# Two accumulators instead of one for the expert adds of a mixture-of-experts layer

## The chip, the cores and the metric

The kernel runs on one core of a Trainium2 chip. The metric is the device time of one execution in microseconds, as the median of several runs. The engines are TensorE (PE, with its weight loads as PEld), VectorE (DVE), ScalarE (ACT), GpSimd (POOL) and SyncE (SP); SP and POOL here mostly issue transfers, which 16 DMA engines carry out.

## The reference

Two layers work on x, a tensor of 16 x 256 x 512 numbers (4096 tokens of 512). Only the last part concerns the change, a feed-forward layer of 64 routed experts, six to a token, with a shared expert beside them:

```
_, topk_idx = jax.lax.top_k(scores, TOPK)          # TOPK = 6 of E = 64
w = w / w.sum(-1, keepdims=True) * ROUTE_SCALE
x_disp = zeros((E, CAP, C)).at[flat_e, pos].set(x_flat[token_ids])   # CAP = 256 slots each
h_r = silu(g_r) * v_r                              # from x_disp @ w_up[e]
out_r = einsum('ech,ehd->ecd', h_r, w_down)
routed = (out_r[flat_e, pos_c] * w).sum(axis=1)    # six rows to a token
x = x + shared + routed
```

So each output row is the sum of the token's row of x, a shared expert's row and at most six rows, one from each expert that the token was sent to.

## The kernel before

The program is a row of stages, with a barrier of all engines between them. A stage is written as one stream of instructions for each engine; semaphores order them, and loops run over tiles of 128 tokens or over experts. The last four stages are those of the feed-forward layer.

**route** goes over the 32 tiles of 128 tokens (NT = 32). For each tile ACT writes the normed rows into one of two buffers (L1534), SP sends them to the tensor `xrows` in memory (L1468), TensorE and VectorE work out the shared expert and the places of the tokens, and SP sends the sum of x and the shared expert to the tensor `acc` in memory (L1470). ACT's third tile takes the first buffer again and so waits until the first tile's rows have left it. Ahead of that loop SP loads the weights and writes rows of zeros behind the last token of `xrows` and `acc` (L1463), for empty slots. POOL scatters the tokens' slots into a table (L1505).

**slot_tokens** turns that table into lists of token numbers on chip.

**experts** runs over the 64 experts, with two buffers for most things (the slot s is the expert's parity). For expert e POOL gathers its 256 rows of `xrows` by two indirect transfers (L1732), three experts ahead; SP loads the expert's weights (L1767, L1768); TensorE transposes the rows of the next expert (L1855), multiplies by the first weights (L1864) and by the second (L1872); between these come a tanh on ACT (L1780) and two products on DVE (L1817, L1819). ACT and DVE scale the result into the buffer `y` (L1786, L1828), and POOL adds it to `acc` in memory by two indirect transfers that accumulate (L1743). Consecutive experts share tokens, and the kernel keeps two adds that may touch the same row of `acc` from being in flight together: add(e) waits until add(e-1) has landed.

```
if type(e) is not int or e > 0:
    pool.wait_ge(added[1 - s], 32 * (i + s))
pool_carry(nc, pool, pad, carried, c)
```

The order on POOL is fixed by hand: gather(e + 3), add(e), gather(e + 4), add(e + 1), and so on with a small instruction (`pool_carry`, L1417) ahead of each. ACT and DVE, too, wait for add(e-2) before they write `y` of expert e.

**deliver** copies `acc` to the output, memory to memory, by 16 transfers of 512 KB on SP (L1898).

Of the kernel before, what the change touches and what calls it, by code (L numbers as in the profile page):

```python
# [16 lines left out]
F32 = mybir.dt.float32  # L17
BF16 = mybir.dt.bfloat16
I32 = mybir.dt.int32
ALU = mybir.AluOpType  # L20
# [3 lines left out]
P = 128  # L24
B, C, L = 16, 256, 512
CT, LT = C // P, L // P
NT = B * CT
# [78 lines left out]
def at(t, i):  # L106

    return t[:, bass.ds(i, 1), :].rearrange("p a n -> p (a n)")
# [1298 lines left out]
E1, TOPK, CAP = 64, 6, 256  # L1407
HE, HS = 64, 128
ST = CAP // P
# [4 lines left out]
def pool_carry(nc, pool, pad, carried, n):  # L1414

    pool.wait_ge(carried, n + 1)  # L1416
    nc.gpsimd.tensor_tensor(pad[:, 1:2], pad[:, 0:1], pad[:, 0:1], ALU.add).then_inc(carried, 1)  # L1417


def route(nc, a, X, shift, rstd, ident, xrows, acc, table):  # L1420

# [3 lines left out]
    with Stage(nc, "route") as st:  # L1427
        xn, xT = st.sb("xn", [P, 2, L]), st.sb("xT", [P, 2, LT, P])
        wg, wu, wd = st.sb("wg", [P, LT, E1]), st.sb("wu", [P, LT, 2 * HS]), st.sb("wd", [P, L])
        e, th = st.sb("e", [P, 2, E1]), st.sb("th", [P, 2, P])  # L1430
        sg, h = st.sb("sg", [P, P]), st.sb("h", [P, P])
        s, t8, rest = st.sb("s", [P, E1 + 2]), st.sb("t8", [P, 8]), st.sb("rest", [P, E1 + 2])
# [7 lines left out]
        none, nonei, zeros = st.sb("none", [E1, CAP, 2]), st.sb("nonei", [E1, CAP], I32), st.sb("zeros", [P, L])  # L1440
        pt, pz, pu = [st.ps(f"pt{i}", [P, LT, P]) for i in range(2)], [st.ps(f"pz{i}", [P, E1]) for i in range(2)], [st.ps(f"pu{i}", [P, 2, P]) for i in range(2)]
        po, pp = st.ps("po", [P, L]), st.ps("pp", [P, E1])
        S = {n: st.sem(n) for n in ("w_loaded made cleared none_done xn_done t_done t_out up_done e_done th_done h_done o_done x_done "
                                    "m_done place_done dve before_done target_ready x_out spare_out").split()}
        row_out, scattered = st.sems("row_out", 2), st.sems("scattered", 2)
        pad, hold, carried = st.sb("pad", [P, 2]), st.sb("hold", [P, 1]), st.sem("carried")
        block = st.block()
# [6 lines left out]
        @block.sync  # L1454
        def _(sp):
            sp.dma_start(wg[:, :, :], a["L1_ffn_w_gate"].rearrange("(k p) e -> p k e", p=P)).then_inc(S["w_loaded"], 16)
            sp.dma_start(wu[:, :, :], a["L1_ffn_w_shared_up"].rearrange("(k p) e -> p k e", p=P)).then_inc(S["w_loaded"], 16)
            sp.dma_start(wd[:, :], a["L1_ffn_w_shared_down"]).then_inc(S["w_loaded"], 16)
            sp.wait_ge(S["none_done"], 4)
            sp.dma_start(table[:, :].rearrange("(e c) a -> e c a", c=CAP), none[:, :, :]).then_inc(S["cleared"], 16)  # L1460
            for j in range(ST):
                for rows in (xrows, acc):
                    sp.dma_start(rows[(NT + j) * P:(NT + j + 1) * P, :], zeros[:, :]).then_inc(S["spare_out"], 16)  # L1463
            with sp.Fori(0, NT // 2) as i:
                for slot in range(2):
                    n = 2 * i + slot
                    sp.wait_ge(S["xn_done"], n + 1)
                    sp.dma_start(xrows[bass.ds(n * P, P), :], xn[:, slot, :]).then_inc(row_out[slot], 16)  # L1468
                    sp.wait_ge(S["x_done"], 1 + n + 1)
                    sp.dma_start(acc[bass.ds(n * P, P), :], at(X, n)).then_inc(S["x_out"], 16)  # L1470
            for slot in range(2):
                sp.wait_ge(row_out[slot], 16 * (NT // 2))
            sp.wait_ge(S["x_out"], 16 * NT)
            sp.wait_ge(S["spare_out"], 16 * 2 * ST)
            sp.wait_ge(S["cleared"], 16)

        @block.gpsimd
# [191 lines left out]
def slot_tokens(nc, table, ids, half_weight, ident):  # L1669

    with Stage(nc, "ids") as st:
        raw = st.sb("raw", [P, P, 2])
        part = st.sb("part", [P, 2, P])
        pi = st.ps("pi", [P, 2, P])
        loaded, made, turned = st.sem("loaded"), st.sem("made"), st.sem("turned")
        block = st.block()

        @block.sync
        def _(sp):
            sp.dma_start(raw[:, :, :], table[:, :].rearrange("(q p) a -> q p a", p=P)).then_inc(loaded, 16)  # L1680

        @block.vector
        def _(dve):
            dve.wait_ge(loaded, 16)
            nc.vector.tensor_copy(part[:, 0, :], raw[:, :, 0])
            nc.vector.tensor_copy(part[:, 1, :], raw[:, :, 1]).then_inc(made, 1)
            dve.wait_ge(turned, 1)
            nc.vector.tensor_copy(ids[:, 0:P], pi[:, 0, :])
            nc.vector.tensor_scalar(half_weight[:, :], pi[:, 1, :], 0.5, None, ALU.mult)
            nc.vector.memset(ids[:, P:P + 2 * ST], 0).then_inc(made, 1)  # L1690
            dve.wait_ge(made, 2)

        @block.tensor
        def _(pe):
            pe.wait_ge(made, 1)
            nc.tensor.transpose(pi[:, 0, :], part[:, 0, :], ident[:, :])
            nc.tensor.transpose(pi[:, 1, :], part[:, 1, :], ident[:, :]).then_inc(turned, 1)


def experts(nc, wup, wdown, xrows, acc, ids, half_weight, ident):  # L1700


    with Stage(nc, "moe") as st:
        ix, iy = st.sb("ix", [P, 2, ST], I32), st.sb("iy", [P, 2, ST], I32)
# [7 lines left out]
        S = {n: st.sem(n) for n in ("ix_done iy_done t_done up_done th_done sg_done h_done d_done").split()}  # L1712
        t_out, d_out = st.sems("t_out", ST), st.sems("d_out", ST)
        gathered, w_loaded, added = st.sems("gathered", 2), st.sems("w_loaded", 2), st.sems("added", 2)
        pad, carried = st.sb("pad", [P, 2]), st.sem("carried")
        block = st.block()
# [6 lines left out]
        @block.gpsimd  # L1723
        def _(pool):
            nc.gpsimd.memset(pad[:, :], 0.0).then_inc(carried, 1)

            def gather(e, s, c):
                pool.wait_ge(S["ix_done"], e + 1)
                pool.wait_ge(S["t_done"], e + 1)
                pool_carry(nc, pool, pad, carried, c)  # L1730
                for j in range(ST):
                    nc.gpsimd.indirect_dma_start(out=xg[:, s, j, :], out_offset=None, in_=xrows[:, :],  # L1732
                                                 in_offset=bass.IndirectOffsetOnAxis(ap=ix[:, s, j:j + 1], axis=0)).then_inc(gathered[s], 16)

            def add(e, s, i, c):
                pool.wait_ge(S["iy_done"], e + 1)  # L1736
                for j in range(ST):
                    pool.wait_ge(d_out[j], 4 + e + 1)  # L1738
                if type(e) is not int or e > 0:
                    pool.wait_ge(added[1 - s], 32 * (i + s))  # L1740
                pool_carry(nc, pool, pad, carried, c)
                for j in range(ST):
                    nc.gpsimd.indirect_dma_start(out=acc[:, :], out_offset=bass.IndirectOffsetOnAxis(ap=iy[:, s, j:j + 1], axis=0),  # L1743
                                                 in_=y[:, s, j, :], in_offset=None, compute_op=ALU.add).then_inc(added[s], 16)

            for e in range(3):
                gather(e, e % 2, e)
            gather(3, 1, 3)
            add(0, 0, 0, 4)
            with pool.Fori(0, E1 // 2 - 2) as i:  # L1750
                for s in (1, 0):
                    e = 2 * i + 2 - s
                    gather(e + 3, 1 - s, 2 * e + 3)
                    add(e, s, i + 1 - s, 2 * e + 4)
            for e in range(E1 - 3, E1):
                add(e, e % 2, e // 2, E1 + e)

            for s in range(2):
                pool.wait_ge(added[s], 32 * (E1 // 2))
# [126 lines left out]
            down(E1 - 1, 1)  # L1886


def deliver(nc, acc, out):

    with Stage(nc, "out") as st:
        done = st.sem("done")
        block = st.block()

        @block.sync
        def _(sp):
            for b in range(B):
                sp.dma_start(out[b], acc[b * C:(b + 1) * C, :]).then_inc(done, 16)  # L1898
            sp.wait_ge(done, 16 * B)


def layer1_ffn(nc, a, X, rstd, shift, ident, out):
    xrows = nc.dram_tensor("xrows", [NT * P + CAP, L], F32, kind="Internal").ap()
    acc = nc.dram_tensor("acc", [NT * P + CAP, L], F32, kind="Internal").ap()
    table = nc.dram_tensor("slot_table", [MOE_SLOTS, 2], F32, kind="Internal").ap()
    with (nc.sbuf_tensor("ids", [P, (E1 + 2) * ST], I32) as ids,
          nc.sbuf_tensor("half_weight", [P, E1 * ST], F32) as half_weight):
        route(nc, a, X, shift, rstd, ident, xrows, acc, table)
        slot_tokens(nc, table, ids, half_weight, ident)
        experts(nc, a["L1_ffn_w_up"], a["L1_ffn_w_down"], xrows, acc, ids, half_weight, ident)  # L1910
        deliver(nc, acc, out)


def program(nc, a, out):
# [41 lines left out]
```

## Time and profile before

| | us |
|---|---|
| time, median of 3 runs (lowest, highest) | 3508.59 (3506.92, 3515.72) |
| span of the profiled execution, first to last instruction | 3555.5 |
| route (from 2633) | 314 |
| slot_tokens (from 2947) | 25 |
| experts (from 2972) | 554 |
| deliver (from 3526 to the end) | 30 |

The profiled execution is the one whose rows are shown; its own time is known by its span alone, which is 46.9 us (1.3%) above the median of the runs. The stages' bounds are read from the first instructions of each stage. A row of the timeline gives the start, the duration, the engine and line, and, in brackets, how long the engine had been idle and what ended that. A busy engine is not necessarily one that decides the time: what counts is which wait ends last.

### The profile page before, as it was taken

What the parts mean: (1) busy time and instruction counts of PE and PEld (TensorE: products, weight loads), DVE (VectorE), ACT (ScalarE), POOL (GpSimd) and SP (SyncE); (2) the same over time, 40 slices, a digit from 0 to 9 for tenths busy, and PEclk for the clock granted to TensorE, in tenths of its full rate; (3) what the DMA queues carried; (4) which work ended last, traced back from release to release, by engine and by line L of the source; (5) the groups of instructions that cost most, each with busy time, mean ns of one, the idle gap of its engine ahead of it and who ended that gap; (6) DMA issues with size and microseconds to landing.
All of it is one profiled execution on the core that took longest, in us unless ns stands there. A gap on an engine that the chain in (4) does not pass through costs nothing. (4 is left out here: it accounts for less than half of the span.)

```text
span 3555.5 us, 49525 instructions
## 1 busy us (share of the span) xinstructions
PE 2753.8 (77%) x13814; PEld 1425.9 (40%) x13814; DVE 2208.1 (62%) x5103; ACT 1178.6 (33%) x1589; POOL 1258.6 (35%) x1338
## 2 busy tenths in 40 slices
PE   5888883378888459999999999999866765777773
PEld 4555552233333213433333333344335553444441
DVE  7899996588888656666656665566426663232331
ACT  5211113533433114444545454444431111111210
POOL 0566660033344131111211111111016664666663
PEclk7999996599999769999999999999987676777876
DMA  4100005100000045433334433443011114888887
GB/s 178 34 21 18 21 15 189 51 1 0 0 0 0 18 92 87 69 60 61 70 62 73 71 63 62 74 67 59 1 39 54 60 54 102 173 171 175 177 176 170
DMA packets 200118, 254.60 MB, mean 72 GB/s; under 512 B 28080, under 2 KB 136880, under 8 KB 199216
## 3 DMA queue, kind: packets, MB, share of 16 engines
q1 hardware_dynamic: 165168, 185.54, 22.9%
q0 software_dynamic: 34816, 67.30, 10.4%
q8 instruction: 81, 1.33, 0.2%
q14 instruction: 53, 0.43, 0.1%
HBM read 174.79 MB, written 85.61 MB: 73 GB/s over the span
## 5 line engine op out<-in xcount | busy, mean ns | idle before, releaser
L1181 DVE TENSOR_REDUCE att_mx<-att_pm 128x1 f32<-128x512 f32 x1024 | 640.2, 683 | 228.6 <-PE att_pm L1351 224.4
L1249 ACT ACTIVATE att_pT<-att_pex 128x1024 f32<-128x1024 f32 x512 | 519.9, 1024 | 496.7 <-PE att_pex L1377 494.9
L1351 PE MATMUL att_pm<-att_ks,att_qs 96*128 96x512 bf16 x1024 | 369.8, 402 | 81.5 <-DVE att_mx L1181 52.9
L1214 POOL TENSOR_TENSOR att_prt<-att_qf,att_prt 128x512 bf16<-128x512 f32 x64 | 74.0, 1156 | 1000.6 <-ACT att_prt L1242 1000.6
L339 PE MATMUL ssm_y<-ssm_kv,ssm_strip 128*128 128x320 f32 x1280 | 373.0, 441 | 64.5 <-DVEq L386 36.8
L1377 PE MATMUL att_pex<-att_qs,att_ks 99*128 99x512 bf16 x1024 | 313.2, 388 | 10.1 <-ACT att_pT L1249 7.4
L339 PEld LDWEIGHTS ssm_y<-ssm_kv,ssm_strip 128*128 128x128 f32 x1280 | 235.3, 191 | 202.0 <-issue 98.7
L1364 PE MATMUL att_pav<-att_pT,att_va 128*32 128x512 f32 x2048 | 251.5, 610 | 18.4 <-issue 18.4
L372 DVE TENSOR_REDUCE qT<-ssm_terms 128x1024 f32 (+1 forms) x128 | 256.8, 2007 | 0.0
L1351 PEld LDWEIGHTS att_pm<-att_ks,att_qs 96*128 96x128 bf16 x1024 | 91.7, 99 | 397.4 <-DVE att_mx L1181 256.0
L1743 POOL DMA_INDIRECT acc<-moe_y,moe_iy x128 | 204.4, 1597 | 52.6 <-issue 51.4
L1505 POOL DMA_INDIRECT slot_table<-route_entry,route_target x192 | 188.0, 979 | 64.5 <-issue 64.5
L300 POOL TENSOR_TENSOR ssm_kv<-ssm_kw 128x640 f32<-128x640 f32 x128 | 160.5, 1255 | 101.1 <-ACT ssm_kw L285 100.9
L310 POOL TENSOR_TENSOR ssm_terms<-ssm_terms 128x384 f32<-128x384 f32 x128 | 127.6, 997 | 161.6 <-DVE ssm_terms L366 161.6
L790 ACT ACTIVATE ffn_th<-ffn_pg,ffn_chalf 128x512 f32<-128x512 f32 x128 | 88.0, 688 | 283.0 <-PE ffn_pv L842 204.7
L842 PE MATMUL ffn_pg<-w1T,ffn_xqT 128*128 128x512 bf16 x512 | 134.2, 385 | 58.1 <-DVE ffn_hm L689 39.0
L1855 PE MATMUL moe_pt<-ident,moe_xg 128*128 128x128 f32 x512 | 90.6, 335 | 110.5 <-DMA moe_xg<-xrows,moe_ix 110.5
L1872 PE MATMUL moe_pd<-moe_wd,moe_h 64*128 64x512 f32 x256 | 162.9, 766 | 13.0 <-DVE moe_h L1819 9.3
L1864 PE MATMUL moe_pu<-moe_xT,moe_wu 128*128 128x256 f32 x512 | 164.2, 476 | 2.7 <-DMA moe_wd<-in_L_ffn_w_down 1.8
L1864 PEld LDWEIGHTS moe_pu<-moe_xT,moe_wu 128*128 128x128 f32 x512 | 115.2, 237 | 84.8 <-issue 61.4
L1377 PEld LDWEIGHTS att_pex<-att_qs,att_ks 99*128 99x128 bf16 x1024 | 99.7, 100 | 104.6 <-ACT att_pT L1249 17.1
L746 POOL TENSOR_TENSOR ffn_pad<-ffn_zero 128x1 f32<-128x1 f32 x128 | 33.5, 262 | 302.2 <-DVE ffn_sc L706 288.1
(269 smaller groups left out, 4598.5 us busy)
## 6 DMA issues: line engine op xcount, KB each, us to landing
qk_parts<-att_prt SPq DMA_DIRECT2D x64, 384.0 KB, 2.5
att_qs<-qk_parts SPq DMA_DIRECT2D x192, 128.0 KB, 4.4
att_ks<-qk_parts SPq DMA_DIRECT2D x192, 128.0 KB, 7.5
moe_wu<-in_L_ffn_w_up SPq DMA_DIRECT2D x64, 256.0 KB
tin_xin<-in_x SPq DMA_DIRECT2D x16, 512.0 KB, 3.3
tin_cin<-in_ctx SPq DMA_DIRECT2D x16, 512.0 KB, 4.1
ssm_strip<-kpad SPq DMA_DIRECT2D x32, 256.0 KB, 3.0
tout_xin<-in_x SPq DMA_DIRECT2D x16, 512.0 KB, 3.4
```

Source lines behind the costliest of these rows:

```text
L300: nc.gpsimd.tensor_tensor(o, a, b, ALU.mult).then_inc(kv_done, 1)
L339: i = nc.tensor.matmul(py[2 * lt + half][:, 0:COLS], strip[:, s, (lt - mt) * P:(lt - mt + 1) * P], kv[:, s, mt, half * COLS:(half + 1) * C ...
L372: nc.vector.tensor_reduce(qT[:, lt, :, bass.ds(HD0 * h, HD0)], terms[:, lt % 2, :, 0:SUMMED * HD0].rearrange("p b (k j) -> p b j k", j=HD0 ...
L1181: nc.vector.tensor_reduce(mx[:, c:c + 1], pm[c % 2][:, :], AX.X, ALU.max).then_inc(S["mx_out"], 1)
L1249: nc.scalar.activation(pT[:, u % 2, h, :, :], pex[h % 2][:, :, :], ACT.Exp, scale=SCALE).then_inc(S["ex_out"], 1)
L1351: nc.tensor.matmul(pm[c % 2][:, :], qs[0:KS, s, j, q * P:(q + 1) * P], ks[0:KS, s, j, :], start=True, stop=True).then_inc(S["mx_mm"], 1)
L1364: mm = nc.tensor.matmul(pav[32 * i:32 * i + 32, :], va[:, s, 2 * half + k, (GH * g + i) * VW:(GH * g + i) * VW + 32], pT[:, half, i, k, :] ...
L1377: mm = nc.tensor.matmul(pex[h % 2][:, k, :], ks[0:KS + PARTS, s, GH * (u // 2) + h, key * P:(key + 1) * P], qs[0:KS + PARTS, s, GH * (u // ...
L1505: nc.gpsimd.indirect_dma_start(out=table[:, :], out_offset=bass.IndirectOffsetOnAxis(ap=target[:, slot, k:k + 1], axis=0), in_=entry[:, sl ...
L1743: nc.gpsimd.indirect_dma_start(out=acc[:, :], out_offset=bass.IndirectOffsetOnAxis(ap=iy[:, s, j:j + 1], axis=0), in_=y[:, s, j, :], in_of ...
L1864: mm = nc.tensor.matmul(pu[s][:, :], wu[:, s, k, :], xT[:, s, k, :], start=(k == 0), stop=(k == LT - 1))
L1872: mm = nc.tensor.matmul(pd[2 * s + j][:, :], h[:, s, j * P:(j + 1) * P], wd[:, s, :], start=True, stop=True)
```

## The change

There are two accumulators in memory, `acc_even` and `acc_odd`. The sum of x and the shared expert goes to `acc_even`; `acc_odd` is set to zero. Experts with an even number add to the one, those with an odd number to the other, so that add(e) waits for add(e-2). The last stage loads both, sums them on VectorE in eight chunks of 1 MB, and stores the sum from ACT's queue. The first pair of POOL's loop is written out ahead of the loop.

```
-                for rows in (xrows, acc):
+                for rows in (xrows, *accs):
                     sp.dma_start(rows[(NT + j) * P:(NT + j + 1) * P, :], zeros[:, :]).then_inc(S["spare_out"], 16)
+            for j in range(NT):
+                sp.dma_start(accs[1][j * P:(j + 1) * P, :], zeros[:, :]).then_inc(S["spare_out"], 16)
...
-                    sp.dma_start(acc[bass.ds(n * P, P), :], at(X, n)).then_inc(S["x_out"], 16)
+                    sp.dma_start(accs[0][bass.ds(n * P, P), :], at(X, n)).then_inc(S["x_out"], 16)
...
-                if type(e) is not int or e > 0:
-                    pool.wait_ge(added[1 - s], 32 * (i + s))
+                if type(e) is not int or e > 1:
+                    pool.wait_ge(added[s], 32 * i)
                 pool_carry(nc, pool, pad, carried, c)
                 for j in range(ST):
-                    nc.gpsimd.indirect_dma_start(out=acc[:, :], out_offset=bass.IndirectOffsetOnAxis(ap=iy[:, s, j:j + 1], axis=0),
+                    nc.gpsimd.indirect_dma_start(out=accs[s][:, :], out_offset=bass.IndirectOffsetOnAxis(ap=iy[:, s, j:j + 1], axis=0),
                                                  in_=y[:, s, j, :], in_offset=None, compute_op=ALU.add).then_inc(added[s], 16)
...
-            for b in range(B):
-                sp.dma_start(out[b], acc[b * C:(b + 1) * C, :]).then_inc(done, 16)
-            sp.wait_ge(done, 16 * B)
+            for c in range(CHUNKS):
+                if c >= 2:
+                    sp.wait_ge(summed, c - 1)
+                sp.dma_start(even[:, c, :], chunk(accs[0][0:NT * P, :], c)).then_inc(even_in[c], 16)
+                sp.dma_start(odd[:, c % 2, :], chunk(accs[1][0:NT * P, :], c)).then_inc(odd_in[c], 16)
+
+        @block.vector
+        def _(dve):
+            for c in range(CHUNKS):
+                dve.wait_ge(even_in[c], 16)
+                dve.wait_ge(odd_in[c], 16)
+                nc.vector.tensor_tensor(even[:, c, :], even[:, c, :], odd[:, c % 2, :], ALU.add).then_inc(summed, 1)
+
+        @block.scalar
+        def _(act):
+            for c in range(CHUNKS):
+                act.wait_ge(summed, c + 1)
+                act.dma_start(chunk(out.rearrange("b c l -> (b c) l"), c), even[:, c, :]).then_inc(done, 16)
+            act.wait_ge(done, 16 * CHUNKS)
```

`chunk(rows, c)` is `rows.rearrange("(p c r) l -> c p (r l)", c=8, r=4)[c]`: partition p holds 32 rows in a row of memory (64 KB), and a chunk takes four of them (8 KB) from each partition. In the first stage of the four, the end of SP's stream also waits for the new zeros.

Where the new zeros stand on SP, in the route stage: before the change the last zeros (L1463) are followed by the loop, whose first transfer is the first tile's normed rows (L1468). Names in brackets are those of semaphores that are used again from earlier stages.

```order
L1463 DMA xrows<-route_zeros 128x512
L1463 DMA acc<-route_zeros 128x512
L1464 UNCONDITIONAL_BRANCH
L1464 ISA
L1468 ISA [waits tin_cr_done]
L1468 DMA xrows<-route_xn 128x512
L1469 REGISTER_ALU
```

After it:

```order
L1463 DMA xrows<-route_zeros 128x512
L1463 DMA acc_even<-route_zeros 128x512
L1463 DMA acc_odd<-route_zeros 128x512
L1465 DMA acc_odd<-route_zeros 128x512 x32
L1466 UNCONDITIONAL_BRANCH
L1466 ISA
L1470 ISA [waits tin_cr_done]
L1470 DMA xrows<-route_xn 128x512
```

The first tile's rows moved behind 32 transfers of 256 KB (and two more for the spare rows) on the same queue.

On POOL, in the loop of the expert stage, the half that ends with an even expert's add. `tin_ct_free` is the semaphore of the even experts' adds (`added[0]`), `tin_k_loaded` that of the odd ones (`added[1]`). Before:

```order
L1732 DMA moe_xg<-xrows,moe_ix 128x512 x2
L1736 REGISTER_ALU
L1738 REGISTER_ALU [waits tin_x_loaded1]
L1416 REGISTER_ALU [waits tin_k_loaded,tin_sd_done,tin_ve_done]
L1417 TENSOR_TENSOR moe_pad<-moe_pad 128x1 [waits tin_k_zero]
L1743 DMA acc<-moe_y,moe_iy 4352x512 x2
```

After:

```order
L1734 DMA moe_xg<-xrows,moe_ix 128x512 x2
L1738 REGISTER_ALU
L1740 REGISTER_ALU [waits tin_x_loaded1]
L1742 ISA [waits tin_sd_done,tin_ve_done]
L1416 REGISTER_ALU [waits tin_ct_free]
L1417 TENSOR_TENSOR moe_pad<-moe_pad 128x1 [waits tin_k_zero]
L1745 DMA acc_even<-moe_y,moe_iy 4352x512 x2
```

The order of gathers and adds on POOL is the same; the semaphore that an even expert's add waits for is now that of the even adds.

## Rows read from the trace of the kernel before

**Rows 1.** The page's first line.

```profile
span 3555.5 us, 49525 instructions
```

**Rows 2.** Windows by stage: us, busy of each engine (count), granted clock, DMA share, GB/s.

```profile
2633.00:2947.00 314.00, 208.64 (x1024) 164.71 (x1024) 195.33 (x1194) 55.73 (x129) 188.28 (x228) 0.73 0.17 60
2972.00:3526.00 554.00, 405.13 (x1280) 245.17 (x1280) 160.55 (x386) 103.19 (x192) 358.70 (x385) 0.77 0.82 167
3003.00:3500.00 497.00, 384.63 (x1208) 232.24 (x1208) 151.19 (x363) 96.96 (x181) 335.82 (x358) 0.78 0.85 173
3526.00:3556.00 30.00, 0.00 (x0) 0.00 (x0) 0.00 (x0) 0.00 (x0) 0.00 (x0) 0.50 0.83 280
```

**Rows 3.** The longest waits from 2830 to 3500: us, times, longest.

```profile
PE moe_pt L1855 <- DMA moe_xg<-xrows,moe_ix: 110.5, 32, 10.2
POOL moe_pad L1417 <- DMA acc<-moe_y,moe_iy: 82.5, 60, 3.1
```

**Rows 4.** Timeline of POOL over one expert.

```profile
3449.57 1.63 POOL L1743 DMA_INDIRECT acc<-moe_y,moe_iy  x1 [0.51 <-issue]
3451.50 1.56 POOL L1743 DMA_INDIRECT acc<-moe_y,moe_iy  x1 [0.30 <-issue]
3452.55 0.74 POOL L1417 TENSOR_TENSOR moe_pad<-moe_pad 128x1 f32<-128x1 f32 x1
3453.44 1.01 POOL L1732 DMA_INDIRECT moe_xg<-xrows,moe_ix  x1 [0.15 <-issue]
3454.76 0.98 POOL L1732 DMA_INDIRECT moe_xg<-xrows,moe_ix  x1 [0.30 <-issue]
3457.02 0.19 POOL L1417 TENSOR_TENSOR moe_pad<-moe_pad 128x1 f32<-128x1 f32 x1 [1.29 <-DMA acc<-moe_y,moe_iy]
3457.73 1.64 POOL L1743 DMA_INDIRECT acc<-moe_y,moe_iy  x1 [0.51 <-issue]
```

**Rows 5.** Timeline of POOL: second transfer of the first and of the last add.

```profile
2994.92 1.57 POOL L1743 DMA_INDIRECT acc<-moe_y,moe_iy  x1 [0.30 <-issue]
...
3516.80 1.55 POOL L1743 DMA_INDIRECT acc<-moe_y,moe_iy  x1 [0.30 <-issue]
```

**Rows 6.** Windows of half a microsecond around POOL's wait.

```profile
3451.00:3451.50 0.50, 0.00 (x0) 0.00 (x0) 0.00 (x0) 0.00 (x0) 0.20 (x1) 1.00 0.18 66
```

**Rows 7.** Timeline of TensorE at either clock: first weights (L1864), second (L1872).

```profile
2984.07 3.75 PE L1864 MATMUL moe_pu<-moe_xT,moe_wu 128*128 128x256 f32 x8 [0.89 <-ACT moe_xT L1775]
...
3453.25 3.78 PE L1872 MATMUL moe_pd<-moe_wd,moe_h 64*128 64x512 f32 x4
...
3461.62 1.98 PE L1872 MATMUL moe_pd<-moe_wd,moe_h 64*128 64x512 f32 x4 [0.58 <-DVE moe_h L1819]
3463.53 1.99 PE L1864 MATMUL moe_pu<-moe_xT,moe_wu 128*128 128x256 f32 x8
```

**Rows 8.** SP's timeline of the last stage, and its queue from 3522: packets, MB, share.

```profile
3525.78 10.95 SPq L1898 DMA_DIRECT2D out<-acc  x16
q1 hardware_dynamic: 512, 8.39, 73.5%
```

**Rows 9.** DMA summary from 596 to 626, an earlier load of 8 MB, in 40 slices.

```profile
GB/s 0 41 109 371 385 311 371 377 366 396 361 415 399 380 401 388 399 388 393 374 391 393 388 388 385 382 382 391 393 388 382 279 19 0 0 0 0 0 0 0
```

**Rows 10.** Group of instructions: a product of two tiles on VectorE; busy, mean ns.

```profile
L689 DVE TENSOR_TENSOR ffn_hm<-ffn_sg,ffn_pv 128x512 f32<-128x512 f32 x128 | 86.7, 677 | 0.1
```

**Rows 11.** Start of the route stage: SP's and ACT's timelines.

```profile
2635.86 0.47 SPq L1463 DMA_DIRECT2D acc<-route_zeros  x1
...
2638.27 0.72 SPq L1468 DMA_DIRECT2D xrows<-route_xn  x1
...
2652.55 0.81 ACT L1534 ACTIVATE route_xn<-X,shift,rstd 128x512 f32<-128x512 f32 x1
...
2663.75 0.28 ACT L1526 ACTIVATE route_th<-route_pu 128x128 f32<-128x128 f32 x1 [9.05 <-DMA aw_raw<-in_L_xattn_Wo]
```

**Rows 12.** DMA summary from 2638 to 2647 in 40 slices.

```profile
GB/s 373 392 419 428 401 391 401 419 428 382 410 382 319 209 91 55 36 18 0 0 0 0 0 73 0 0 0 0 0 0 0 0 0 0 0 0 0 0 0 0
```

More of the change, by code:

```diff
@@ L1417, in pool_carry, with route @@
     nc.gpsimd.tensor_tensor(pad[:, 1:2], pad[:, 0:1], pad[:, 0:1], ALU.add).then_inc(carried, 1)
-def route(nc, a, X, shift, rstd, ident, xrows, acc, table):
+def route(nc, a, X, shift, rstd, ident, xrows, accs, table):
     with Stage(nc, "route") as st:
@@ L1473, in _ @@
             sp.wait_ge(S["x_out"], 16 * NT)
-            sp.wait_ge(S["spare_out"], 16 * 2 * ST)
+            sp.wait_ge(S["spare_out"], 16 * (3 * ST + NT))
             sp.wait_ge(S["cleared"], 16)
@@ L1697, in _, with experts @@
             nc.tensor.transpose(pi[:, 1, :], part[:, 1, :], ident[:, :]).then_inc(turned, 1)
-def experts(nc, wup, wdown, xrows, acc, ids, half_weight, ident):
+def experts(nc, wup, wdown, xrows, accs, ids, half_weight, ident):
     with Stage(nc, "moe") as st:
@@ L1749, in _, with pair @@
             add(0, 0, 0, 4)
-            with pool.Fori(0, E1 // 2 - 2) as i:
+            def pair(i):
                 for s in (1, 0):
@@ L1754, in _ @@
                     add(e, s, i + 1 - s, 2 * e + 4)
+            pair(0)
+            with pool.Fori(1, E1 // 2 - 2) as i:
+                pair(i)
             for e in range(E1 - 3, E1):
@@ L1886, in _, with deliver, chunk @@
             down(E1 - 1, 1)
-def deliver(nc, acc, out):
+def deliver(nc, accs, out):
+    RUN, ROWS = 4, NT
+    CHUNKS = ROWS // RUN
     with Stage(nc, "out") as st:
-        done = st.sem("done")
+        even, odd = st.sb("even", [P, CHUNKS, RUN * L]), st.sb("odd", [P, 2, RUN * L])
+        even_in, odd_in = st.sems("even_in", CHUNKS), st.sems("odd_in", CHUNKS)
+        summed, done = st.sem("summed"), st.sem("done")
         block = st.block()
+        def chunk(rows, c):
+            return rows.rearrange("(p c r) l -> c p (r l)", c=CHUNKS, r=RUN)[c]
         @block.sync
         def _(sp):
-            for b in range(B):
-                sp.dma_start(out[b], acc[b * C:(b + 1) * C, :]).then_inc(done, 16)
-            sp.wait_ge(done, 16 * B)
+            for c in range(CHUNKS):
[15 more added lines that the diff above has]
+            act.wait_ge(done, 16 * CHUNKS)
 def layer1_ffn(nc, a, X, rstd, shift, ident, out):
     xrows = nc.dram_tensor("xrows", [NT * P + CAP, L], F32, kind="Internal").ap()
-    acc = nc.dram_tensor("acc", [NT * P + CAP, L], F32, kind="Internal").ap()
+    accs = [nc.dram_tensor(n, [NT * P + CAP, L], F32, kind="Internal").ap() for n in ("acc_even", "acc_odd")]
     table = nc.dram_tensor("slot_table", [MOE_SLOTS, 2], F32, kind="Internal").ap()
@@ L1907, in layer1_ffn @@
           nc.sbuf_tensor("half_weight", [P, E1 * ST], F32) as half_weight):
-        route(nc, a, X, shift, rstd, ident, xrows, acc, table)
+        route(nc, a, X, shift, rstd, ident, xrows, accs, table)
         slot_tokens(nc, table, ids, half_weight, ident)
-        experts(nc, a["L1_ffn_w_up"], a["L1_ffn_w_down"], xrows, acc, ids, half_weight, ident)
-        deliver(nc, acc, out)
+        experts(nc, a["L1_ffn_w_up"], a["L1_ffn_w_down"], xrows, accs, ids, half_weight, ident)
+        deliver(nc, accs, out)
 def program(nc, a, out):
```

## The prediction

> **What bounds the kernel now.** I went to the windows by stage first, because the change touches three of them. The expert stage is the long one: 554 us of a span of 3555.5 us [rows 1, 2]. There no engine is busy throughout: TensorE 385 of 497 us, GpSimd 336, and the DMA engines at a share of 0.85. So something is waited for. The longest waits name two candidates [rows 3]: TensorE waits 110.5 us for gathered rows, and GpSimd 82.5 us, in 60 waits, for an add to land. The timeline of GpSimd over one expert shows how the two hang together [rows 4]. It issues the two halves of an add (3449.57 and 3451.50), then the two halves of a gather, and is through with that at 3455.74. The next add could go out, but it starts only at 3457.73, since the wait for the add of 3451.50 ended at about 3456.9. A gather stands behind its add in the same instruction stream, so it goes out late too, and that is what TensorE waits for. In the DMA engines the wait leaves a hole: half a microsecond at a share of 0.18 [rows 6]. The period of an expert follows from the first and last add: (3516.80 - 2994.92)/63 = 8.28 us [rows 5]. So the chain from add to add is the bound, and the reader should see that it is only a little longer than what the engines need anyway.
>
> The last stage takes 30 us, of which the DMA engines are busy 0.83; 8.39 MB cross from memory to memory in 16 transfers [rows 2, 8]. The route stage takes 314 us for 32 tiles with a DMA share of 0.17, so its bytes cost nothing now, only what stands in order behind them.
>
> **The change, part by part.**
>
> *Experts: the shorter wait.* What is late next, once add(e) waits for add(e-2)? Three things stand close together.
> GpSimd: after a gather ends it needs what it needs now after an add: the second add ends at 3453.06, the next transfer starts at 3453.44, 0.38 us with the small instruction inside. The next add would then start at 3455.74 + 0.38 = 3456.12, so 6.55 us after 3449.57 [rows 4].
> DMA: a share of 0.85 of 8.28 us is 7.0 us of packet time to an expert [rows 2]. The bytes do not change. Where packets of two queues overlap they are counted twice, so the true floor may lie a little lower.
> TensorE: 384.6 us over 497/8.28 = 60 experts is 6.4 us at a granted clock of 0.78 [rows 2], plus about half a microsecond in which the second product waits for tanh and products. Its level matters: the two products of an expert take 1.99 + 1.98 us at 2.4 GHz and 3.75 + 3.78 us at 1.2 GHz [rows 7].
> The highest of the three is 7.0 us. Three limits so close do not overlap perfectly, so I take 7.2 us. Gain: 63 x (8.28 - 7.2) = 68 us. Bounds: 6.55 us gives 109 us; 8.28 us, if another wait takes the whole place, gives nothing.
> The wait of ACT and VectorE for add(e-2) ahead of `y` stays. It now comes into play: add(e) goes out about 1 us after add(e-2) landed at the earliest. But that loop spans two experts, and an add takes about 7.3 us from the start of its first half to landing [rows 4], so it allows about 5 us to an expert and does not bind.
>
> *Deliver: 30 us become about 74.* Before, 8.39 MB are moved once. After, both accumulators are read (16.8 MB) and the sum is written (8.4 MB): 25.2 MB through the same 16 engines. The rate is read from an earlier load of 8 MB that filled them, some 390 GB/s [rows 9]: 25.2/0.39 = 64.5 us. To it come the 5 us of today's stage in which the engines are not busy (0.17 of 30 us, start and landing), VectorE's last sum (a product of 512 columns takes 677 ns [rows 10], so 2048 columns 4 x 0.677 = 2.7 us), and a second trip to memory for the last store, about 2 us. Together 74, so 44 us more. VectorE's other seven sums lie beside the transfers: 2.7 us against the 5.4 us that the next chunk's 2 MB take. With only two buffers for the odd half, a chunk's load waits for the sum two chunks ahead, while another chunk is on its way; that cover holds as long as a sum and a trip (5 us) are no longer than that chunk. Bounds: 36 us more if reads and writes overlap better (420 GB/s as in [rows 12]), 55 more if each chunk leaves a hole of a microsecond or so.
>
> *Route: the zeros.* 34 more transfers of 256 KB are 8.9 MB. They stand on SP ahead of the first tile's rows (L1468), which ACT's third tile waits for before it takes that buffer again. At the 400 GB/s of that burst [rows 12] they take 22 us; SP's issue, about half a microsecond each [rows 11], is 17 to 20 us and hides beneath. Today the burst dies out at about 2642 [rows 12], so the first rows would land at about 2664 instead, and ACT's third tile, which starts at 2652.55 [rows 11], would start 12 us later. Behind it on ACT stand the copy and the functions of that tile, and TensorE and VectorE wait for them; nothing in the stage has spare time to win it back, but ACT idles 9 us ahead of 2663.75 [rows 11], and part of that may be used up by the delay. So between 5 and 14 us; I take 10.
>
> *The rest* costs nothing: the loop's first pair written out on GpSimd is a few instructions, and a few more semaphores are cleared at a barrier.
>
> *Sum.* -68 + 44 + 10 = -14 us. The durations come from the profiled execution, whose span is 46.9 us over the median; the stages concerned are 898 of 3555.5 us, so scaling them by 1.3% would move the sum by well under 1 us. Against the median: 3508.6 - 14 = **3495 us**.
>
> **A rule against the change.** The new loads step through memory in a way that no row here shows: 128 rows of 8 KB that stand 64 KB apart, while the load of [rows 9] held 390 GB/s with its rows. The Trainium skill ("DMA: Bandwidth & Descriptors", in the table of the section "Latency and other measured facts") tells of copies whose row pitch is a large power of two: 207 GB/s at 512 KB and less beyond it. It has no figure for 64 KB. At 207 GB/s, which is then an estimate by that page, the last stage would take 122 us for its bytes instead of 64.5, and the kernel would end near 3552; by the rows' rate it ends at 3495.
>
> **The rivals.**
>
> *TensorE takes the place of the add (slower, 0.25).* If the clock stays at its lower level for most experts, the two products alone take 7.5 us, and with the tanh and the two products on VectorE between them about 9. The mean clock of 0.78 speaks for a mixture, and so against a full loss; a denser stream should raise it. A weight load that comes late, or gathers that queue behind two adds, would look the same. The price is 63 us for each microsecond of period; the point from which it decides is 54/63 = 0.86 us, a period of 7.42 us. At 7.5 to 8.28 the time is 3514 to 3563, around 3535.
>
> *The last stage's loads run at half rate (slower, 0.10).* Streams that step in lockstep through memory could collide. Half of 390 GB/s is 129 us of bytes, 65 more than in the sum: about 3558. Against it: the long load of [rows 9] and the stores of [rows 12] both held their rate; for it: no row has this step.
>
> *The adds overlap in the DMA engines, and GpSimd becomes the bound (faster, 0.17).* In the expert stage a share of 0.85 moves 173 GB/s [rows 2], where a load moved 390 [rows 9]; so part of its packets' time may be waiting rather than work, and another add beside it could use that time. The period then falls to 6.55 to 6.9 us: 3454 to 3476, say 3465.
>
> *That the change does not do what it says* I leave out: the order on GpSimd shows the other semaphore, and `y` has two buffers, so two adds can be in flight.
>
> **How the numbers follow.** The forecast has 0.48; its own range is a period of 7.0 to 7.45 us with the bounds of the two costs, 3475 to 3520. No change can be told from one of less than 0.3%, 10.5 us, so the bounds are 3498 and 3519. Faster: the third rival's 0.17 and 0.32 of the forecast, 0.49. Same: 0.15 of the forecast and 0.07 of the first rival, 0.22. Slower: 0.18 of the first rival, 0.10 of the second and 0.01 of the forecast, 0.29. The range over all, 3455 to 3545, leaves out the end of the third rival, the worst of the first and most of the second.
>
> **What would show it.** Right: adds at a period near 7.2 us, GpSimd's wait for an add nearly gone, a DMA share of 0.95 or more in the expert stage; a last stage of about 74 us at 390 GB/s; ACT's third tile about 12 us later, and the route stage 10 us longer. Wrong: a period that stays above 7.4 us with TensorE at a clock of 0.7 or less or with long waits for weights; GB/s in the last stage near 200; a route stage that is not longer at all, or longer by more than 15 us.

## The result, and the profile after

The changed kernel takes 3453.6 us (median of 4 runs, 3451.55 to 3457.6) against 3507.8 us for the kernel before in the same session: a ratio of 0.985, with a 95% interval of 0.983 to 0.986, so 54 us faster. In a later session it was 3458.3 against 3500.6 us, a ratio of 0.987 (0.985 to 0.990). The forecast had 3495 us and a range of 3455 to 3545 us; the direction was right, and the gain was four times as large as forecast.

The profile after, first its windows by stage: route, the middle of the experts, the last stage (they answer to [rows 2]; columns as there).

```profile
2636.00:2933.00 297.00, 181.07 (x1024) 138.11 (x1024) 200.24 (x1216) 55.78 (x129) 198.13 (x238) 0.82 0.30 94
2970.00:3360.00 390.00, 320.90 (x1169) 206.21 (x1168) 148.29 (x352) 96.56 (x176) 328.89 (x352) 0.89 1.00 217
3385.00:3451.30 66.30, 0.00 (x0) 0.00 (x0) 18.34 (x8) 0.00 (x0) 0.00 (x0) 0.50 0.93 380
```

The expert stage now keeps the DMA engines at a share of 1.00 and TensorE at a granted clock of 0.89 (a mean over its two levels, 1.2 and 2.4 GHz, as a share of the higher); before it was 0.85 and 0.78. The 297 us of the route stage do not compare with the 314 us of [rows 2]: that window ends before its stage, as the first experiment shows. The add transfers by tile: count; shortest, median and longest time on GpSimd in ns; start of the first and of the last (they answer to [rows 5]).

```profile
L1745 POOL DMA_INDIRECT acc_even<-moe_y,moe_iy x64: 1551/1584/1661, 2957.7 to 3369.9; - x64
L1745 POOL DMA_INDIRECT acc_odd<-moe_y,moe_iy x64: 1552/1566/1642, 2964.3 to 3375.6; - x64
```

From the first half of the first add to the second half of the last there are 63 periods and the 1.9 us between two halves [rows 4]: (3375.6 - 2957.7 - 1.9)/63 = 6.60 us, which was 8.28 us by [rows 5]. GpSimd's timeline over one expert shows what sets it (it answers to [rows 4]):

```profile
3104.78 1.64 POOL L1745 DMA_INDIRECT acc_even<-moe_y,moe_iy  x1 [0.16 <-issue]
3106.72 1.57 POOL L1745 DMA_INDIRECT acc_even<-moe_y,moe_iy  x1 [0.30 <-DVE moe_ix L1813]
3107.78 0.75 POOL L1417 TENSOR_TENSOR moe_pad<-moe_pad 128x1 f32<-128x1 f32 x1
3108.69 1.00 POOL L1734 DMA_INDIRECT moe_xg<-xrows,moe_ix  x1 [0.16 <-issue]
3109.99 0.98 POOL L1734 DMA_INDIRECT moe_xg<-xrows,moe_ix  x1 [0.30 <-issue]
3111.00 0.20 POOL L1417 TENSOR_TENSOR moe_pad<-moe_pad 128x1 f32<-128x1 f32 x1
3111.36 1.63 POOL L1745 DMA_INDIRECT acc_odd<-moe_y,moe_iy  x1 [0.16 <-issue]
```

One transfer follows the other after 0.3 to 0.4 us, the small instruction inside, with no wait between them (the gap is the same 0.30 us where a row names another engine): 3111.36 - 3104.78 = 6.58 us. Read so for each expert, from the start of one add to the start of the next, 54 of the first 60 periods lie between 6.55 and 6.67 us, six are longer (6.86 to 8.18), and the last three, which have no gathers left between their adds, are shorter. Over the stages of [rows 3], GpSimd's wait for an add is gone from the list of waits, and what TensorE waits for is another transfer:

```profile
PE moe_pu L1870 <- DMA moe_wd<-in_L_ffn_w_down: 43.1, 37, 2.2
```

The start of the route stage, on SP and on ACT (it answers to [rows 11]): SP is busy for 22.9 us with the 32 transfers of zeros, and ACT's third tile waits 19.4 us for the first tile's rows.

```profile
2642.80 22.91 SPq L1465 DMA_DIRECT2D acc_odd<-route_zeros  x32
...
2666.07 0.41 SPq L1470 DMA_DIRECT2D xrows<-route_xn  x1
...
2674.37 0.81 ACT L1536 ACTIVATE route_xn<-X,shift,rstd 128x512 f32<-128x512 f32 x1 [19.40 <-DMA xrows<-route_xn]
```

The last stage, SP's and VectorE's timeline:

```profile
3385.21 0.36 SPq L1915 DMA_DIRECT2D out_even<-acc_even  x1
...
3392.45 2.29 DVE L1923 TENSOR_TENSOR out_even<-out_even,out_odd 128x2048 f32<-128x2048 f32 x1 [19.59 <-DMA out_odd<-acc_odd]
...
3444.14 2.29 DVE L1923 TENSOR_TENSOR out_even<-out_even,out_odd 128x2048 f32<-128x2048 f32 x1 [5.10 <-DMA out_odd<-acc_odd]
```

The summary of its DMA in 40 slices of 1.7 us:

```profile
GB/s 73 357 401 445 411 440 411 289 406 421 401 293 430 425 426 435 411 445 411 445 416 430 425 435 421 430 430 426 430 416 435 406 450 411 435 230 0 377 249 0
```

VectorE waits for every chunk's odd half, so the transfers set the stage, at some 430 GB/s for most of its second half.

### The profile page after: what moved, and what is told of

The parts are those of the page before. It is cut to its first block and busy times, and to the rows that moved or that the text cites. A ratio compares the mean times of both kernels' runs of the same rounds, so it can differ in the third digit from the quotient of the medians.

```text
span 3451.3 us, 49602 instructions
## 1 busy us (share of the span) xinstructions
PE 2676.8 (78%) x13814; PEld 1382.0 (40%) x13814; DVE 2228.9 (65%) x5111; ACT 1181.8 (34%) x1589; POOL 1260.9 (37%) x1338
## 5 line engine op out<-in xcount | busy, mean ns | idle before, releaser
L1878 PE MATMUL moe_pd<-moe_wd,moe_h 64*128 64x512 f32 x256 | 127.8, 619 | 30.9 <-DVE moe_h L1825 30.8
L284 ACT COPY ssm_qw<-qT 128x512 f32 x32 | 19.8, 618 | 360.3 <-DVEq L387 360.3
L1734 POOL DMA_INDIRECT moe_xg<-xrows,moe_ix x128 | 127.3, 995 | 31.8 <-issue 26.3
```

What stands on the lines that cost most here:

```text
L1878: mm = nc.tensor.matmul(pd[2 * s + j][:, :], h[:, s, j * P:(j + 1) * P], wd[:, s, :], start=True, stop=True)
```

## The experiments

Times from different sessions are set side by side below; the kernel before had medians of 3500.6 to 3507.8 us in them, so a few us between sessions say nothing. In the profiles the route stage starts anywhere from 2629 to 2653 us, though nothing ahead of it was changed. Periods and windows of one stage are therefore better evidence here than whole times.

**The kernel before, once more.** No edit.

> The kernel before, unchanged, profiled once more. Its first profile had a span of 3555.5 us against a median of 3508.6 us, and its route stage ran at about 9.4 us to a tile, while that of the changed kernel ran at 7.4 us to a tile. Theory P (the first profile was an odd execution): the new profile has a span near 3506 us, and most of the missing 47 us is missing from the route stage, which then takes about 265 us. Theory R (the change itself makes the route loop faster, by putting its tiles in another phase): the route stage takes about 314 us again, and the span is near 3555 or the time is lost elsewhere. In both the period of the adds in the expert stage stays near 8.3 us.

Measured: 3497.9 us. The page's first line:

```profile
span 3496.2 us, 49525 instructions
```

And its windows by stage, as in [rows 2]:

```profile
2633.00:2914.00 281.00, 182.63 (x1024) 139.41 (x1024) 201.43 (x1216) 55.29 (x129) 197.64 (x238) 0.83 0.20 68
2950.00:3440.00 490.00, 381.06 (x1199) 230.22 (x1197) 149.27 (x358) 95.89 (x179) 333.10 (x357) 0.79 0.86 176
3467.00:3496.20 29.20, 0.00 (x0) 0.00 (x0) 0.00 (x0) 0.00 (x0) 0.00 (x0) 0.50 0.88 287
```

The add transfers by tile:

```profile
L1743 POOL DMA_INDIRECT acc<-moe_y,moe_iy x128: 1551/1574/1658, 2939.2 to 3457.7; - x128
```

Theory P holds. The table that the route stage fills is read by the next stage at 2913.8 us here and at 2967.8 us in the first profile: 281 us from the route stage's first instruction, where the first profile had 335. (In the table of stages above, the bound at 2947 us between route and slot_tokens therefore stands 21 us too early.) The first profile's route stage had a lower clock, 0.73 [rows 2] against 0.83. The expert stage is nearly the same in both: a period of 8.20 us here, 8.28 us there. This profile is the one to subtract from below.

**The old wait put back.**

```
-                if type(e) is not int or e > 1:
-                    pool.wait_ge(added[s], 32 * i)
+                if type(e) is not int or e > 0:
+                    pool.wait_ge(added[1 - s], 32 * (i + s))
```

> The changed kernel with one wait put back: add(e) again waits for add(e-1). Two accumulators, the zeros and the new last stage stay. Theory G (the shorter wait gives the whole gain, and GpSimd is the bound afterwards): the period of the adds goes from 6.6 back to about 8.3 us, 63 x 1.7 = 105 us more, so about 3559 us; against the kernel before it then shows what zeros and last stage cost together, about 52 us. Rival (two separate tensors in memory make the adds themselves land sooner, or the last stage and the route are where the time went): the period stays below 7.8 us and the time below 3530 us.

Measured: 3556.1 us, 1.015 (1.012 to 1.017) of the kernel before, so 52 us slower than it and 103 us slower than the changed kernel of the first session. The add transfers by tile:

```profile
L1745 POOL DMA_INDIRECT acc_even<-moe_y,moe_iy x64: 1551/1584/1658, 2966.5 to 3477.2; - x64
L1745 POOL DMA_INDIRECT acc_odd<-moe_y,moe_iy x64: 1551/1566/1640, 2976.1 to 3485.4; - x64
```

The period is 8.21 us again: two tensors by themselves change nothing in it, and the whole gain is the wait's. The 52 us are the price of the zeros and of the last stage together.

**The zeros inside the route loop.**

```
-            for j in range(NT):
-                sp.dma_start(accs[1][j * P:(j + 1) * P, :], zeros[:, :]).then_inc(S["spare_out"], 16)
...
                     sp.dma_start(accs[0][bass.ds(n * P, P), :], at(X, n)).then_inc(S["x_out"], 16)
+                    sp.dma_start(accs[1][bass.ds(n * P, P), :], zeros[:, :]).then_inc(S["spare_out"], 16)
```

> The changed kernel with the 32 zero transfers of the odd accumulator moved into the route loop, one behind each tile's store of the sum. Theory Z (the zeros cost time only since the first tile's rows stand behind them on SP's queue): ACT's third tile, which now waits 19 us, starts again about 20 us after the stage's start, the rest of the loop is as it was, and the kernel takes 15 to 19 us less than the changed one, about 3436 us. Rival (the delay is won back later in the stage, since the first tiles also wait for code and the like): 0 to 6 us less, 3448 to 3454 us. Rival (one more transfer in each tile slows the loop): slower than 3454 us.

Measured: 3433.4 us, 0.981 (0.979 to 0.984). The window of the route stage:

```profile
2629.00:2909.00 280.00, 183.05 (x1024) 139.35 (x1024) 200.03 (x1216) 55.73 (x129) 197.94 (x238) 0.83 0.33 100
```

It takes 280 us where the changed kernel takes 297 and the kernel before 281: the bytes cost nothing, the place in the queue costs all of it. Once more, in one session with the changed kernel:

> The changed kernel, unchanged, on the same chip and in the same rounds as the version with the zeros in the loop. Theory Z (the zeros ahead of the loop cost about 16 us): a ratio to the kernel before of about 0.985, as measured first, and 16 us more than the version with the zeros in the loop.

> The changed kernel with the zeros moved into the route loop, once more beside it. Theory Z: a ratio of about 0.980, 16 us below the changed kernel, so that it beats both. Rival (the 20 us seen between two sessions were those of the sessions): less than 5 us between the two.

Measured: 3458.3 us for the changed kernel and 3442.6 us for this one, 0.987 (0.985 to 0.990) and 0.983 (0.980 to 0.986) of the kernel before: 16 us apart, as by theory Z, with intervals that touch. By its median it beats the kernel before in both sessions, and the changed kernel in the one that has both.

**The zeros alone.** The kernel before with a second tensor that gets the 34 transfers of zeros ahead of the loop and is used for nothing.

```
-                for rows in (xrows, acc):
+                for rows in (xrows, acc, second):
...
+            for j in range(NT):
+                sp.dma_start(second[j * P:(j + 1) * P, :], zeros[:, :]).then_inc(S["spare_out"], 16)
```

> The kernel before, with the zeros of a second accumulator written in the route stage and nothing else of the change. Theory Z (the first tile's rows stand behind them on SP's queue): ACT's third tile starts about 19 us later and the kernel takes 14 to 20 us more than before, a ratio of 1.004 to 1.006. Rival (the delay is won back in the stage): 0 to 6 us more.

Measured: 3521.1 us, 1.0046 (1.0024 to 1.0068) of the kernel before: 16 us more, with an interval of 8 to 24. ACT's third tile:

```profile
2675.30 0.81 ACT L1536 ACTIVATE route_xn<-X,shift,rstd 128x512 f32<-128x512 f32 x1 [21.54 <-DMA xrows<-route_xn]
```

That is 40.4 us after the stage's first instruction; in the second profile of the kernel before it is 19.4 us. The stage takes 300 us, 19 more than the 281 us there. With the zeros ahead of the loop it took 300 us with the old wait put back and 301 us in the changed kernel's later profile as well; the 297 us of the first profile of the changed kernel are the least of the four.

**Half of the gather on SP.** Is it GpSimd that binds at 6.6 us, or the DMA engines at a share of 1.00?

```
-                for j in range(ST):
+                for j in range(1):
                     nc.gpsimd.indirect_dma_start(out=xg[:, s, j, :], ...
...
+                sp.wait_ge(S["t_done"], e + 1)
+                sp.dma_start(xg[:, s, 1, :], xrows[0:P, :]).then_inc(copied[s], 16)
```

> The changed kernel with the second half of each gather taken from GpSimd: SP loads the first 128 rows of the same tensor, as many bytes, into the place of the second half, so the outputs are not the reference's. Bytes through the DMA engines in the expert stage stay the same. GpSimd's floor falls by one gather transfer, 0.99 + 0.30 us, from 6.55 to about 5.3 us. Theory G (GpSimd's own instructions are the bound at 6.6 us): the period falls clearly below 6.6 us, to 5.9 or less if the DMA engines allow it, 45 us or more off the expert stage, below 3410 us. Rival D (the DMA engines, at a share of 1.00 now, are the bound): the period stays at 6.4 to 6.6 us, and the time within 12 us of 3454 us. Rival T (TensorE with late weights is the bound): the same, with waits for weights that grow.

Measured: 3428.4 us, 25 us below the changed kernel of the first session (17 us by the two ratios to the kernel before). The add transfers by tile:

```profile
L1745 POOL DMA_INDIRECT acc_even<-moe_y,moe_iy x64: 1545/1564/1623, 2954.5 to 3336.8; - x64
L1745 POOL DMA_INDIRECT acc_odd<-moe_y,moe_iy x64: 1542/1554/1597, 2960.1 to 3342.6; - x64
```

And its window of the expert stage:

```profile
2970.00:3320.00 350.00, 293.05 (x1144) 185.18 (x1143) 144.26 (x344) 94.43 (x172) 260.79 (x286) 0.95 1.04 235
```

The period is 6.13 us on average. It falls, with the same bytes, so GpSimd did bind. But it does not stay at GpSimd's new floor of 5.3 us: single periods lie between 5.1 and 9.0 us, so something else holds some experts up. Neither theory had this size.

**GpSimd's work lengthened.** The small instruction ahead of each add works on 256 columns:

```
-                pool_carry(nc, pool, pad, carried, c)
+                pool.wait_ge(carried, c + 1)
+                nc.gpsimd.tensor_tensor(pad[:, W:2 * W], pad[:, 0:W], pad[:, 0:W], ALU.add).then_inc(carried, 1)
```

> The changed kernel with the small instruction ahead of each add on GpSimd made to work on 256 columns instead of one, some 0.4 to 0.6 us more for an expert (its duration in this run's rows decides). Theory G (GpSimd is the bound at 6.6 us): the period grows by as much as GpSimd's work on an expert grows, about 0.5 us, and the kernel by about 30 us, to 3484 us; the share of the DMA engines falls below 1.00. Rival D (the DMA engines are the bound and GpSimd has time to spare): the period grows by less than 0.2 us and the time by less than 12 us.

Measured: 3481.2 us, 28 us above the changed kernel. The groups of instructions on GpSimd show the lengthened one at 0.62 us (the mean, 623 ns), where it had 0.20. It and the adds by tile, whose period is 6.93 us on average:

```profile
L1746 POOL TENSOR_TENSOR moe_pad<-moe_pad 128x256 f32<-128x256 f32 x45 | 28.0, 623 | 0.9
L1748 POOL DMA_INDIRECT acc_even<-moe_y,moe_iy x64: 1552/1585/1647, 2967.0 to 3399.9; - x64
L1748 POOL DMA_INDIRECT acc_odd<-moe_y,moe_iy x64: 1552/1567/1628, 2974.0 to 3405.3; - x64
```

The window of its expert stage:

```profile
2982.00:3302.00 320.00, 264.18 (x925) 163.39 (x924) 120.07 (x278) 75.78 (x139) 276.13 (x275) 0.87 0.94 206
```

Of 0.42 us, 0.33 appear in the average period, and the DMA share falls. That is theory G, and the single periods show it whole: each of the first 60 lies between 6.97 and 7.03 us, which is the usual 6.58 us of the changed kernel and the 0.42 us. The average shows less since the changed kernel's six long periods are gone.

**A quarter of the weights.** From the third expert on:

```
-                    sp.dma_start(wu[:, s, :, :], wup[bass.ds(e, 1), :, :]...
-                    sp.dma_start(wd[:, s, :], wdown[bass.ds(e, 1), :, :]...
+                    sp.dma_start(wu[:, s, 0:1, :], wup[bass.ds(e, 1), 0:P, :]...
+                    sp.dma_start(wd[0:16, s, :], wdown[bass.ds(e, 1), 0:16, :]...
```

> The changed kernel in which only the first two experts' weights are loaded whole; of later ones a quarter, 96 KB instead of 384 KB, so that most of the weights are those of the first experts and the outputs are not the reference's. The expert stage moves 1.13 MB instead of 1.41 MB to an expert; GpSimd's instructions stay. Theory G: the period stays at 6.5 to 6.6 us, the DMA share falls to about 0.85, and TensorE's waits for weights vanish; the time stays within 8 us of the changed kernel, 3446 to 3460 us. Rival D (the DMA engines bind at a share of 1.00): the period falls by up to a fifth, to 5.8 us or less, 45 us or more.

Measured: 3446.5 us, 7 us below the changed kernel of the first session, with intervals that overlap. The adds have an average period of 6.48 us:

```profile
L1745 POOL DMA_INDIRECT acc_even<-moe_y,moe_iy x64: 1552/1585/1661, 2956.7 to 3363.1; - x64
L1745 POOL DMA_INDIRECT acc_odd<-moe_y,moe_iy x64: 1552/1566/1642, 2963.3 to 3367.1; - x64
```

The window of the expert stage:

```profile
2972.00:3292.00 320.00, 266.10 (x974) 161.65 (x973) 123.14 (x292) 78.22 (x146) 274.17 (x293) 0.90 0.93 174
```

A fifth fewer bytes to an expert (174 GB/s over 6.48 us against 217 over 6.60) give 0.12 us on average and nothing of the usual period: each of the first 60 lies between 6.56 and 6.61 us, GpSimd's own time. What went with the bytes are the six long periods of the changed kernel. So the DMA engines at a share of 1.00 were not the bound.

**Both at once.** The half of the gather on SP, and a quarter of the weights from the third expert on.

> Both at once: the second half of each gather is a plain load by SP, and later experts' weights are a quarter; the outputs are not the reference's. With half of the gather moved alone the period was 6.13 us at a DMA share above 1, and GpSimd's floor would be 5.3 us. If the DMA engines were what held that run at 6.13 us, the period now falls to between 5.3 and 5.7 us, the time to 3375 to 3400 us. If TensorE's own chain held it (two products, tanh and products, about 5.9 to 6.1 us at 2.4 GHz with its waits), the period stays at 5.9 to 6.1 us and the time at 3415 to 3428 us.

Measured: 3386.3 us. The adds have an average period of 5.46 us:

```profile
L1745 POOL DMA_INDIRECT acc_even<-moe_y,moe_iy x64: 1545/1564/1624, 2963.3 to 3304.0; - x64
L1745 POOL DMA_INDIRECT acc_odd<-moe_y,moe_iy x64: 1542/1554/1597, 2968.8 to 3309.4; - x64
```

The window of the expert stage:

```profile
2978.00:3298.00 320.00, 285.21 (x1174) 181.60 (x1173) 145.81 (x351) 96.35 (x177) 267.12 (x291) 0.98 1.02 209
```

So the weights' bytes did hold the half gather at 6.13 us, and without them the period comes to within 0.2 us of GpSimd's floor again. Whether they did so by filling the DMA engines or by weights that landed late is not told apart. TensorE, at a clock of 0.98, keeps up with 5.46 us.

## Why the prediction was wrong

*What bounded the kernel before* was right: the chain from add to add, 8.2 us to an expert. With the old wait put back the period is 8.21 us, with the new one 6.60 us, all else in the kernel equal.

*The step that failed* is the new period: "The highest of the three is 7.0 us. Three limits so close do not overlap perfectly, so I take 7.2 us." It measured 6.60 us, and 63 x 0.6 = 38 us of the 41 us by which the forecast missed are this one term (63 x 0.08 = 5 us come off it, since the period before is 8.20 us by the second profile). GpSimd's floor of 6.55 us, which the prediction worked out row by row, was right to 0.05 us and was the bound: with less work on it the period fell, with 0.42 us more work the usual period grew by 0.42 us. The other two were no floors, and three limits that stood close did not add to one another.
For the DMA engines I took the share of 0.85 as work that would stay. The same bytes took 0.86 x 8.20 = 7.05 us of packet time to an expert in the kernel before, 1.00 x 6.60 = 6.6 us in the changed one and 1.04 x 6.13 = 6.4 us with half of the gather on SP. So packet time was no fixed amount of work (that part of it is waiting is the likely reading, but no run shows it by itself), and a share of 1.00 did not mean that the DMA engines bound. With all the bytes and less on GpSimd, the experiment with half a gather came down to 6.13 us on average.
For TensorE I took the clock of the stage before, 0.78. With shorter waits it rose to 0.89, and in the densest run to 0.98, and TensorE's busy time fell from 6.4 to 320.9/(390/6.60) = 5.4 us to an expert. Over the runs the clock was the higher, the shorter the period: 0.79 at 8.20 us, 0.87 at 6.93, 0.89 at 6.60, 0.90 at 6.48, 0.95 at 6.13, 0.98 at 5.46. So its 6.4 us were what it took while it was kept waiting, and the first rival, TensorE in the place of the add, fell with them.
The third rival named this, with GpSimd as the bound and 6.55 to 6.9 us, and had a chance of 0.17. That its lower end, 3454 us, is the measured time to the microsecond is in part luck: it rests on 44 and 10 us for the two costs, which measured 37 and 16 and so come to nearly the same sum.

*Deliver*: right in its mechanism, transfers that set the time and sums that hide. 66.1 us from the first issue instead of 74, so 37 us more instead of 44: the term used 390 GB/s, and the stage ran at about 430. (The lower bound of 36 us was worked out wrongly: at the 420 GB/s named beside it the same terms give 40.) The Trainium skill's rule on row pitch ("DMA: Bandwidth & Descriptors", section "Latency and other measured facts") gives 207 GB/s for each direction of a copy at a pitch of 512 KB, beside 214 that it calls full; the prediction's 122 us took the 207 as the rate of loads and stores together. This trace has a pitch of 64 KB and shows no loss: loads and stores together ran at about 430 GB/s. No run here has a pitch of 512 KB. The second rival fell with this rate. VectorE's sum took 2.29 us, 2.7 us by the term.

*Route*: right in its mechanism, mis-sized the other way: 297 instead of 281 us, 16 us more instead of 10. The zeros took 22.9 us on SP alone, 0.72 us each, and the first tile's rows landed 8 us after that. These 8 us are what the term left out: it had the rows land as the burst of zeros ends. ACT's third tile started 38.5 us after the stage's first instruction instead of 19.4, so 19 us later instead of 12. Of these, 3 us came back in this profile and at most 2 in the three others with the zeros ahead of the loop, where the stage took 19 to 20 us more.

*The sum* by the measured terms, from the second profile of the kernel before: 63 x (8.20 - 6.60) = 101 us less, 37 and 16 us more, so 48 us less. The two spans differ by 44.9 us, and the changed kernel's route stage started 3.3 us later, so the last four stages together took 48.2 us less. The two terms of cost were off in opposite ways and nearly cancelled, which was luck; the period did not cancel. The assumption that the 46.9 us of the first profile lay evenly over the stages was wrong too: the route stage alone was 54 us longer there than in the second profile. No term rested on it beyond the period's 0.08 us.

## What to carry to other kernels

When a wait is about to be taken away, lay each engine's own instructions end to end, with their gaps: here that gave the next period to 0.05 us. A share of packet time, or a busy time at a lowered clock, read while everything waits, can lie above what those engines need, as both did here; take it as a floor only after a run that changes it alone. And transfers whose bytes cost nothing can still cost most of their length (16 to 20 of 22.9 us here), if something that is waited for stands behind them in a queue: put them behind it.

## What the runs showed of the hardware

An indirect transfer of 128 rows of 2 KB kept GpSimd busy for 1.55 to 1.59 us when it accumulates and for 0.99 to 1.02 us when it gathers (medians, about the same in every run), and an expert's four make up 1.64 + 1.57 + 1.00 + 0.98 = 5.2 of its 6.58 us. The Trainium skill ("DMA: Bandwidth & Descriptors", section "SWDGE vs HWDGE vs iDMA") says that GpSimd computes the descriptors of such transfers (the entries that say what is moved where) in software. The trace agrees: GpSimd is the bound with 5.2 us of transfers and no arithmetic but the two small instructions.

One profile of the kernel before had a route stage of 335 us at a granted clock of 0.73 (over its first 314 us), another 281 us at 0.83, with the same instructions. What sets it to the slower pace was not settled.
